# A scratch memset of GpSimd in front of its waits for TensorE, in a two-layer graph network

## The chip, the cores and the metric

One NeuronCore of a Trainium2 chip runs the whole program in one launch. The metric is device time in microseconds (us); three executions were timed. Each gather is an indirect DMA that GpSimd issues itself: it makes the descriptors of 128 rows, and the DMA engines then fetch them.

## The reference, cut to what matters

Two layers of message passing run over the same 400,000 edges (sorted by destination) of 12,500 nodes with 32 features. The first makes a weight matrix for each edge with a small network, multiplies it with the features of the source node and sums by destination; the second is an attention with a softmax over the edges of each destination. Each ends with a residual and a layer norm.

```python
x = silu(edge_radial @ W1 + b1); x = silu(x @ W2 + b2); tpw = x @ W3 + b3
...
m0 = ALPHA * (einsum('eu,euw->ew', hs_e * sh0[:, None], W00) + ...)
agg = segment_sum(messages, dst, num_segments=n_atoms) / sqrt(AVG_NEI)
...
e = s_src[src] + s_dst[dst]; e = where(e >= 0, e, LEAKY_SLOPE * e)
ex = exp(e - segment_max(e, dst)[dst]); alpha = ex / segment_sum(ex, dst)[dst]
out = segment_sum(h[src] * alpha[:, None], dst)
...
x = _layernorm(x + _L0_gnn_ref(...)); x = _layernorm(x + _L1_gnn_ref(...))
```

## The kernel before, in words

Each of the 128 partitions holds 3125 consecutive edges, so an edge tile is one edge of each partition. Every engine has its own program, written out by hand, and the engines meet only in semaphores.

**Stage 0** (first layer) goes through 131 iterations of 24 tiles, in four groups `k` of six tiles. TensorE runs the edge network of a group: `layer1` (L581), `layer2` (L585) and `layer3` (L595), with ScalarE's Silu between them (L679 after `layer1`, L685 after `layer2`). VectorE multiplies the result in PSUM with the gathered rows (L953, L962), reduces, and scans along the edges. The rows of the source nodes come into `rows` by GpSimd's gathers, one for each tile: six in groups 0 and 2, five in groups 1 and 3. The sixth tile of groups 1 and 3 is found by TensorE itself: `find_tile` (L604) multiplies a one-hot matrix that ScalarE makes (L707, L710) with the node features, 14 matmuls in one run, and VectorE picks the row (L1053). In the first 101 iterations GpSimd makes one gather more (`gather_dst_row`), for a search of segment ends.

`gather_again` sets when the gathers of a group begin. It waits for `tpw_used` (VectorE has used the rows of the group four before), and then for TensorE: for `tpw_ready` (`layer3` of two groups before) in even groups, for `layers_done` (a `layer1`) in odd ones.

**Stage 1** (second layer) goes through 125 blocks of 25 tiles. GpSimd gathers 17 of them from `table` into `ring` (double buffered), TensorE finds the other eight (`find_rows`, L662, 14 matmuls for each tile, one of eight PSUM banks after the other), and VectorE makes the one-hot matrices (L1253, 14 instructions in a block), picks (L1268, L1276) and does the softmax scans. `gather_block` waits for `found_ready`, TensorE's count of found tiles, in front of gathers 0, 4, 8 and 12, so GpSimd keeps step with TensorE; the hazard itself is covered by `ring_used`.

Between the stages GpSimd gathers one row for each node and scatters the attention scores; those parts have no wait for TensorE. A helper records every gather, so all of them stand at L475.

Of the kernel before, what the change touches and what calls it, by code (L numbers as in the profile page):

```python
# [13 lines left out]
P = 128  # L14
# [8 lines left out]
SLOTS = 4  # L23
# [29 lines left out]
GT1 = BT - PT  # L53
# [17 lines left out]
assert XROWS * 2 >= ITERS + 3 and BX % 2 == 0 and BX <= 512 and FIRST_FOUND == 2  # L71
BLOCK_STEPS = 6
PART = 6
PACE, LAG = 4, 2
BIG = 1.0e30
EPS = 1e-5


def build(nc, x, x_wide, x_t, src, src_pe, src_rows, src_pex, src_rowsx, dst, dst_firsts, dst_edges, sh, radial_t, w1, b1, w2, b2, w3, b3, w_self,
# [17 lines left out]
    with ExitStack() as ctx:  # L97
        def sb(name, shape, dt=F32):
            return ctx.enter_context(nc.sbuf_tensor(name, shape, dt))
# [4 lines left out]
        def sem(name):  # L104
            return ctx.enter_context(nc.semaphore(name))
# [78 lines left out]
        firsts_less = sb("firsts_less", [P, SEARCHES + 1])  # L184
        half_firsts = sb("half_firsts", [P, 1])
        row_i = sb("row_i", [P, 1], I32)
        rows_all = [sb(f"rows_all{i}", [P, NJ + 1]) for i in range(2)]
        cnt_all = sb("cnt_all", [P, SEARCHES])
        upto = [sb(f"upto{i}", [P, NJ + 1]) for i in range(2)]
# [138 lines left out]
        run_ready, run_stored = sem("run_ready"), [sem(f"run_stored{i}") for i in range(2)]  # L328

        decay_ready = sem("decay_ready")  # L330
        added, scanned1 = sem("added"), sem("scanned1")

        def rows_until(it):
# [138 lines left out]
        @block.gpsimd  # L472
        def _(pool):
            def gather(dest, source, index):
                return pool.indirect_dma_start(out=dest, out_offset=None, in_=source,  # L475
                                               in_offset=bass.IndirectOffsetOnAxis(ap=index, axis=0))

            def scatter(dest, source, index):
                return pool.indirect_dma_start(out=dest, in_=source, in_offset=None,
                                               out_offset=bass.IndirectOffsetOnAxis(ap=index, axis=0),  # L480
                                               bounds_check=E - 1, oob_is_err=False)

            def gather_tiles(m, k, all_tiles):
                for t in range(GT if all_tiles or k % HALF == 0 else GT - 1):
                    gather(rows[:, k, t, :], x_wide[:, :], idx[:, m, k * GT + t:k * GT + t + 1])\
                        .then_inc(rows_in[k // HALF], 16)

            def gather_again(it, k, m, loads, all_tiles=False):
                pool.wait_ge(tpw_used, it * SLOTS + k - 1)
                if k % HALF == 0:  # L490
                    pool.wait_ge(tpw_ready, it * SLOTS + k - 1)
                else:
                    pool.wait_ge(layers_done, it * SLOTS + k)
                if k == 0:
                    pool.wait_ge(idx_in[m], loads * 16 + 16)
                pool.nop(nofuse=True)
                gather_tiles(m, k, all_tiles)

            def gather_pair(pair, searching):
                for m in range(2):  # L500
                    for k in range(SLOTS):
                        gather_again(pair * 2 + m, k, m, pair)
                    if searching:
                        gather_dst_row(pair * 2 + m)

            def gather_dst_row(it):
                pool.wait_ge(row_ready, it + 1)
                pool.nop(nofuse=True)
                gather(dst_row[:, :], dst_rows[:, :], row_i[:, :]).then_inc(dst_row_in, 16)

            def gather_block(b, pair, k):
                pool.wait_ge(ring_used, b + 1)
                pool.wait_ge(idx1_in[k], pair * 16 + 16)
                pool.nop(nofuse=True)
                for t in range(GT1):
                    if t % PACE == 0 and t < GT1 - 1:
                        pool.wait_ge(found_ready, b * PT + PT + t // PACE * 2 - LAG)
                        pool.nop(nofuse=True)
                    gather(ring[:, k, t, :], table[:, :], idx1[:, k, t:t + 1]).then_inc(ring_in[k], 16)

            def patch(scan, width, layer):

                gather(edge_row[:, 0:width], scan[:, :], first_i[:, :]).then_inc(edge_row_in, 16)
                pool.wait_ge(edge_new_ready, layer + 1)
                scatter(scan[:, :], edge_new[:, 0:width], first_i[:, :]).then_inc(edge_row_out, 16)
                pool.wait_ge(edge_row_out, 16 * (layer + 1))

            def gather_nodes(agg, scan, layer):
                for j in range(NJ):
                    gather(agg[:, j, :], scan[:, :], end_i[:, j:j + 1])\  # L530
                        .then_inc(batch_in[layer][j // BJ], 16)


            pool.wait_ge(idx_in[0], 16)
            for k in range(SLOTS):
                gather_tiles(0, k, True)
            gather_dst_row(0)
            for k in range(SLOTS):
                gather_again(1, k, 1, 0, True)
            gather_dst_row(1)  # L540
            with pool.Fori(FIRST_FOUND // 2, SEARCHES // 2) as pair:
                gather_pair(pair, True)
            for k in range(SLOTS):
                gather_again(SEARCHES - 1, k, 0, SEARCHES // 2)
            gather_dst_row(SEARCHES - 1)
            for k in range(SLOTS):
                gather_again(SEARCHES, k, 1, SEARCHES // 2)
            with pool.Fori(SEARCHES // 2 + 1, ITERS // 2) as pair:
                gather_pair(pair, False)
            gather_again(ITERS, 0, 0, ITERS // 2, True)  # L550
            pool.memset(ident[:, :], 0.0).then_inc(ident_base, 1)
            pool.wait_ge(ident_base, 1)
            pool.affine_select(out=ident[:, :], in_=ident[:, :], compare_op=ALU.not_equal, fill=1.0,
                               base=0, pattern=[[-1, P]], channel_multiplier=1).then_inc(ident_ready, 1)
            pool.wait_ge(masks_ready, 1)
            pool.wait_ge(sums_stored[0], 16 * (ITERS // 2 + 2))
            pool.wait_ge(sums_stored[1], 16 * (ITERS // 2 + 1))
            patch(scan0, D, 0)
            pool.wait_ge(nodes_ready, 1)
            gather_nodes(agg0, scan0, 0)  # L560
            pool.wait_ge(starts_zeroed, 16)
            for j in range(NJ):
                if j % BJ == 0:
                    pool.wait_ge(h1_ready, j // BJ + 1)
                scatter(starts[:, :], tval[:, j:j + 1], start_i[:, j:j + 1]).then_inc(starts_out, 16)
            pool.wait_ge(table_out, 16 * NBATCH)
            with pool.Fori(0, PAIRS) as pair:
                for k in range(2):
                    gather_block(pair * 2 + k, pair, k)
            gather_block(BLOCKS - 1, PAIRS, 0)  # L570
            pool.wait_ge(run_stored[0], 16 * (PAIRS + 2))
            pool.wait_ge(run_stored[1], 16 * (PAIRS + 1))
            patch(scan1, SW, 1)
            gather_nodes(agg1, scan1, 1)
# [263 lines left out]
        def _(dve):  # L838
            done = [0]

            def link(ins):

                done[0] += 1
                ins.then_inc(vec_step, 1)
                dve.wait_ge(vec_step, done[0])
# [273 lines left out]
            link(dve.tensor_tensor(chain_r[:, :], chain_r[:, :], cont_r[:, :], ALU.mult))  # L1119
            dve.tensor_scalar(contpen_r[:, :], cont_r[:, :], BIG, -BIG, ALU.mult, ALU.add)  # L1120
            link(dve.tensor_scalar(chainpen_r[:, :], chain_r[:, :], BIG, -BIG, ALU.mult, ALU.add))
            link(dve.tensor_scalar(prod_f[:, 0:T], dstf[:, :], dstf[:, 0:1], 0.0, ALU.is_equal, ALU.add,
# [70 lines left out]
            link(last)  # L1193
            link(dve.tensor_scalar(pen, keep[:, :], BIG, -BIG, ALU.mult, ALU.add))

# [46 lines left out]
            link(dve.memset(msgs_f[:, 0:3 * TW * BT], 0.0))  # L1242
            link(dve.memset(run[:, 0, 0, SW - 1:SW], -BIG))  # L1243
            dve.sem_inc(row0_ready, 1)
# [36 lines left out]
            def softmax_block(b, pair, k):  # L1281
# [38 lines left out]
                dve.wait_ge(added, b + 1)  # L1320
                for f in range(0, TW, PART):
                    part = slice(f * BT, min(f + PART, TW) * BT)
                    ins = dve.tensor_tensor_scan(got_f[k][:, part], decay_f[:, part], acc_f[:, part], 0.0,
# [21 lines left out]
            link(dve.tensor_copy(val, hid[0:TW, 1, 0:P]))  # L1345
            link(dve.tensor_tensor_scan(cum, chainpen_r[:, :], mx, -BIG, ALU.add, ALU.max))
            link(dve.memset(old[:, 0:1], -BIG))
            link(dve.tensor_tensor(old[:, 1:P], cum[:, 0:P - 1], chainpen_r[:, 1:P], ALU.add))
# [109 lines left out]
```

## Time and profile before

| | us |
|---|---|
| timed, median of 3 | 7906.93 (7906.14 to 7907.43) |
| profiled execution, span (nothing else of it is recorded, so it stands for its own time) | 8423.6 |
| TensorE busy, weight loads beside it | 6705.5, 5191.3 |
| VectorE busy | 6512.7 |
| ScalarE busy | 2820.1 |
| GpSimd busy | 5375.5 |

The profiled execution is 516.7 us longer than the median. Busy time counts the work of an engine and not its waits. A row of the trace that names "remote" as releaser is a wait whose end the profile can't put down to an instruction, and in the chain such time is called "another core or an unknown queue"; there is one core here, so no other core is meant.

### The profile page before, as it was taken

The numbers are of one execution on the slowest core, as the hardware profiler recorded it, in microseconds if no ns is written. First come the engines' busy times: TensorE is split into PE (matmuls) and PEld (weight loads), VectorE is DVE, ScalarE is ACT, GpSimd is POOL, SyncE is SP. The second block draws the span as 40 slices with busy tenths as digits, with TensorE's granted clock in tenths as the row PEclk, the third lists the DMA queues.
The fourth block names the chain that finished last, engine by engine and source line by source line (L and its number), as shares of the span: only waits on it lengthen the run. The fifth ranks groups of instructions, "written<-read, shape, count | busy, mean of one in ns | idle before, by whom it ended". The sixth has DMA issues, their size and how long they took to land.

```text
span 8423.6 us, 93644 instructions
## 1 busy us (share of the span) xinstructions
PE 6705.5 (80%) x26126; PEld 5191.3 (62%) x26126; DVE 6512.7 (77%) x11130; ACT 2820.1 (33%) x4982; POOL 5375.5 (64%) x5400
## 2 busy tenths in 40 slices
PE   6777777777777777777777508999999999999992
PEld 4555555555555555555555407888888888888881
DVE  7888877888878787888787537878787788787874
ACT  4555555555545545544444201111111111111110
POOL 5666666666656666666565566666666666666666
PEclk8888888888888888888888659999999999999996
DMA  2222122222222211211111202222222222222221
GB/s 62 42 41 42 40 41 42 42 42 41 41 39 42 41 41 38 42 39 35 34 33 32 48 18 47 50 51 48 48 53 48 48 48 53 48 48 53 48 48 27
DMA packets 318658, 363.23 MB, mean 43 GB/s; under 512 B 157447, under 2 KB 259511, under 8 KB 317963
## 3 DMA queue, kind: packets, MB, share of 16 engines
q0 software_dynamic: 175840, 136.07, 12.2%
q1 hardware_dynamic: 142794, 226.94, 8.4%
q14 instruction: 19, 0.15, 0.0%
q8 instruction: 5, 0.08, 0.0%
HBM read 251.38 MB, written 111.20 MB: 43 GB/s over the span
## 4 chain that ended last, share of the span: by engine, by line
PE 59%; issue 16%; another core or an unknown queue 9%; DVE 8%; ACT 6%; POOL 1%; DMA 1%; ACTq 0%; DVEq 0%; SPq 0%; POOLq 0%
PE tpw L662 26%; PE tpw L595 12%; PE hid L662 8%; PE hid L604 4%; PE hid L585 4%; PE hid L581 4%; ACT early L685 2%; ACT nearx L707 1%; POOL msgs L475 1%; ACT hid L679 1%; DVE early L974 1%; DVE prod L962 1%; DVE msgs L1023 1%; DVE prod L953 1%
## 5 line engine op out<-in xcount | busy, mean ns | idle before, releaser
L475 POOL DMA_INDIRECT early<-in_x_wide,idx x2870 | 2803.5, 977 | 1793.9 <-issue 1724.5
L475 POOL DMA_INDIRECT prod<-table,idx x2125 | 2180.5, 1026 | 1023.1 <-issue 597.1
L662 PE MATMUL tpw<-highs,hot 128*128 128x462 f32 x5250 | 1993.8, 380 | 78.1 <-issue 62.1
L662 PE MATMUL tpw<-lows,hot 128*128 128x462 f32 x5250 | 1979.3, 377 | 50.9 <-issue 50.3
L595 PE MATMUL tpw<-w3s,early 128*128 128x256 f32 x6252 | 1842.4, 455 | 6.9 <-issue 6.9
L595 PEld LDWEIGHTS tpw<-w3s,early 128*128 128x128 f32 x6252 | 1384.4, 229 | 575.5 <-issue 341.9
L662 PEld LDWEIGHTS tpw<-highs,hot 128*128 128x128 f32 x5250 | 1007.2, 192 | 234.7 <-issue 107.0
L662 PEld LDWEIGHTS tpw<-lows,hot 128*128 128x128 f32 x5250 | 1002.1, 191 | 186.1 <-issue 75.4
L685 ACT ACTIVATE early<-hid,b2s 64x384 f32<-64x384 f32 x1042 | 601.5, 577 | 1008.9 <-PE hid L585 570.1
L581 PE MATMUL hid<-early,w1s 16*128 16x384 f32 x1044 | 546.3, 607 | 485.3 <-ACT early L685 410.0
L585 PE MATMUL hid<-hid,w2s 128*128 128x384 f32 x1042 | 499.2, 563 | 500.2 <-ACT hid L679 274.0
L604 PE MATMUL hid<-x_highs,hotx 128*128 128x448 f32 x1792 | 770.2, 430 | 116.5 <-DVE pickedx L1053 114.1
L815 ACT ACTIVATE big<-diff 128x25 f32<-128x25 f32 x125 | 28.1, 225 | 2384.9 <-DVE diff L1303 1018.0
L935 DVE TENSOR_TENSOR bprod<-hv,sh 128x288 f32<-128x288 f32 (+1 forms) x261 | 121.8, 467 | 891.9 <-ACT hv L698 582.5
L1253 DVE TENSOR_SCALAR hot<-big,bases 128x512 fp32r<-128x512 f32 x1764 | 725.1, 482 | 0.2 <-DVE prod L1243 0.2
L953 DVE TENSOR_TENSOR prod<-tpw,early 128x1152 f32<-128x1152 f32 x521 | 700.3, 1344 | 24.3 <-remote 24.1
L604 PE MATMUL hid<-x_lows,hotx 128*128 128x448 f32 x1792 | 700.5, 391 | 0.0
L962 DVE TENSOR_TENSOR prod<-tpw,hv 128x1152 f32<-128x1152 f32 x521 | 700.1, 1344 | 0.0
L1268 DVE TENSOR_TENSOR prod<-tpw,mask 128x462 f32<-128x462 f32 x750 | 467.6, 637 | 274.7 <-remote 158.3
L662 PE MATMUL hid<-highs,hot 128*128 128x462 f32 x1750 | 656.7, 375 | 9.8 <-issue 9.7
L662 PE MATMUL hid<-lows,hot 128*128 128x462 f32 x1750 | 652.6, 373 | 7.5 <-issue 7.4
L581 PEld LDWEIGHTS hid<-early,w1s 16*128 16x128 f32 x1044 | 170.9, 204 | 737.4 <-issue 476.7
(186 smaller groups left out, 8729.0 us busy)
## 6 DMA issues: line engine op xcount, KB each, us to landing
big<-qrows SPq DMA_DIRECT2D x126, 512.0 KB
scan<-prod SPq DMA_DIRECT2D x125, 425.0 KB
scan<-sums SPq DMA_DIRECT2D x130, 384.0 KB
early<-in_x_wide,idx POOLq DMA_INDIRECT x2870
prod<-table,idx POOLq DMA_INDIRECT x2125
qbx<-qx SPq DMA_DIRECT2D x131, 128.0 KB
early<-in_radial_t SPq DMA_DIRECT2D x262, 48.0 KB
sh<-in_sh SPq DMA_DIRECT2D x131, 48.0 KB
```

Of the source, the lines that this page charges most:

```text
L475: return pool.indirect_dma_start(out=dest, out_offset=None, in_=source, in_offset=bass.IndirectOffsetOnAxis(ap=index, axis=0))
L581: pe.matmul(hid[:, 0, 0:HC], w1s[:, :], rad[:, k, :], start=True, stop=True).then_inc(layers_done, 1)
L585: pe.matmul(hid[:, 0, 0:HC], w2s[:, :], hid1[:, :], start=True, stop=True).then_inc(layer2_done, 1)
L595: mm = pe.matmul(tpw_v(b)[:, t, :], hid2[:, b, at:at + P], w3s[:, :], start=True, stop=True)
L604: mm = pe.matmul(hid[:, 1, 0:BX], hotx[m][:, g, h * P:(h + 1) * P], x_split(s, g), start=g == 0 and s == 0, stop=g == NBATCH - 1 and s == ...
L662: mm = pe.matmul(found[i][:, 0:BC], hot(c)[:, g, at:at + P], split(s, g), start=g == 0 and s == 0, stop=g == NBATCH - 1 and s == SPLITS - 1)
L685: ins = act.activation(hid2[0:HR, b, half * HC:(half + 1) * HC], hid[units, 0, 0:HC], ACT.Silu, bias=b2s[units, :])
L935: dve.tensor_tensor(bprod[:, 0:tiles, :, :], hv[:, h, 0:tiles, :].rearrange("p t (i u) -> p t i u", i=3), sh1.rearrange("p o i t -> p (o t ...
L953: dve.tensor_tensor(prod_a[b].rearrange("p (t w u) -> p t w u", t=GT, w=MUL), w[:, :, 0:3 * MUL * MUL].rearrange("p t (w u) -> p t w u", w ...
L962: dve.tensor_tensor(prod_b[b].rearrange("p (t i w u) -> p t i w u", t=GT, i=3, w=MUL), w[:, :, 3 * MUL * MUL:].rearrange("p t (w u) -> p t ...
L1253: ins = dve.tensor_scalar(hot(c)[:, g, :], qb[k][:, first_tile * P:end_tile * P], slot_of[:, g:g + 1], None, ALU.is_equal)
L1268: dve.tensor_tensor(picked[i % 2], found[i][:, 0:BC].rearrange("p (w a) -> p w a", a=BJ), mask[:, k, i:i + 1, :].to_broadcast([P, TW, BJ]) ...
```

## The change

A helper `pause` is added to GpSimd's program. It clears the first columns of a scratch tile by a memset that increments a semaphore when it is done, and then waits for that semaphore. It stands in front of every wait for TensorE: four times in an iteration of stage 0 (1000 columns) and four times in a block of stage 1 (700 columns). No wait and no gather is taken away or moved to another place.

```diff
+PAUSE, PAUSE1 = 1000, 700
 PACE, LAG = 4, 2
+QUIETS = GT1 // PACE
...
+        paused = sb("paused", [P, PAUSE])
...
+        quiet, quiet1 = sem("quiet"), sem("quiet1")
...
+            def pause(columns, signal, count):
+                pool.memset(paused[:, 0:columns], 0.0).then_inc(signal, 1)
+                pool.wait_ge(signal, count)
+
...
             def gather_again(it, k, m, loads, all_tiles=False):
+                pause(PAUSE, quiet, (it - 1) * SLOTS + k + 1)
                 pool.wait_ge(tpw_used, it * SLOTS + k - 1)
                 if k % HALF == 0:
                     pool.wait_ge(tpw_ready, it * SLOTS + k - 1)
...
                 for t in range(GT1):
                     if t % PACE == 0 and t < GT1 - 1:
+                        pause(PAUSE1, quiet1, b * QUIETS + t // PACE + 1)
                         pool.wait_ge(found_ready, b * PT + PT + t // PACE * 2 - LAG)
```

GpSimd's program (POOL) in the loop of stage 0 of the kernel before, from the first instruction behind the gathers of group 0 to the gathers of group 2 (`early<-in_x_wide,idx` is a gather into `rows`):

```order
L493 REGISTER_ALU [waits tpw_used]
L475 DMA early<-in_x_wide,idx 128x48 [waits layers_done]
L475 DMA early<-in_x_wide,idx 128x48 x4
L475 DMA early<-in_x_wide,idx 128x48 [waits tpw_used,tpw_ready]
L475 DMA early<-in_x_wide,idx 128x48 x5
```

The same place of the changed kernel, whose lines stand some lines further down:

```order
L488 MEMSET paused 128x1000
L489 REGISTER_ALU
L502 REGISTER_ALU [waits tpw_used,quiet]
L479 DMA early<-in_x_wide,idx 128x48 [waits layers_done]
L479 DMA early<-in_x_wide,idx 128x48 x4
L488 MEMSET paused 128x1000
L489 REGISTER_ALU
L479 DMA early<-in_x_wide,idx 128x48 [waits tpw_ready,quiet,tpw_used]
L479 DMA early<-in_x_wide,idx 128x48 x5
```

Each group of gathers now has a memset ahead of it, and GpSimd's program goes on to the wait for TensorE only when that memset, and so every gather queued ahead of it, is through the engine.

GpSimd's program in the loop of stage 1 of the kernel before, gathers 4 to 11 of a block (`prod<-table,idx` is a gather into `ring`):

```order
L517 REGISTER_ALU
L475 DMA prod<-table,idx 128x33 [waits found_ready]
L475 DMA prod<-table,idx 128x33 x3
L517 REGISTER_ALU
L475 DMA prod<-table,idx 128x33 [waits found_ready]
L475 DMA prod<-table,idx 128x33 x3
```

The same gathers of the changed kernel:

```order
L488 MEMSET paused 128x700
L489 REGISTER_ALU
L527 REGISTER_ALU [waits quiet1]
L479 DMA prod<-table,idx 128x33 [waits found_ready]
L479 DMA prod<-table,idx 128x33 x3
L488 MEMSET paused 128x700
L489 REGISTER_ALU
L527 REGISTER_ALU [waits quiet1]
L479 DMA prod<-table,idx 128x33 [waits found_ready]
L479 DMA prod<-table,idx 128x33 x3
```

Here too nothing changes its place; every fourth gather has a memset and a wait for it ahead. The programs of the other engines hold the same instructions in the same order as before.

## Rows read from the trace of the kernel before

**Rows 1.** The page: the chain that ended last, by engine and line.

```profile
PE 59%; issue 16%; another core or an unknown queue 9%; DVE 8%; ACT 6%; POOL 1%; DMA 1%; ACTq 0%; DVEq 0%; SPq 0%; POOLq 0%
```

**Rows 2.** Two stages by windows: us, then busy (count) of each engine, clock, DMA share.

```profile
100.00:4676.00 4576.00, 3522.30 (x11644) 2415.55 (x11643) 3687.63 (x4569) 2302.48 (x4290) 2815.48 (x2886) 0.87 0.20 39
5051.00:8254.00 3203.00, 3040.56 (x13999) 2664.33 (x14000) 2564.51 (x6121) 445.90 (x557) 2180.16 (x2125) 0.98 0.23 49
```

**Rows 3.** GpSimd's groups: count | busy us, mean ns | idle before, releasers.

```profile
L475 POOL DMA_INDIRECT early<-in_x_wide,idx x2870 | 2803.5, 977 | 1793.9 <-issue 1724.5 <-PE hid L581 31.1 <-DVE prod L962 19.0
L475 POOL DMA_INDIRECT prod<-table,idx x2125 | 2180.5, 1026 | 1023.1 <-issue 597.1 <-remote 185.1 <-PE tpw L662 181.6
L475 POOL DMA_INDIRECT dst_row<-in_dst,row_i x101 | 95.8, 949 | 30.8 <-issue 30.8
L551 POOL MEMSET ident<- 128x128 f32 x1 | 0.2, 219 | 0.0
L1449 POOL MEMSET const-float32-1.0<- 128x1 f32 x1 | 0.1, 106 | 0.0
```

**Rows 4.** Stage 0 in order of time: start, length, engine, instruction [idle before].

```profile
2008.48 0.95 POOL L475 DMA_INDIRECT early<-in_x_wide,idx  x1 [0.31 <-issue]
2009.73 0.95 POOL L475 DMA_INDIRECT early<-in_x_wide,idx  x1 [0.30 <-issue]
2010.43 0.37 PE L604 MATMUL hid<-x_lows,hotx 128*128 128x448 f32 x1
2010.73 0.91 PE L581 MATMUL hid<-early,w1s 16*128 16x384 f32 x2
2013.61 0.95 POOL L475 DMA_INDIRECT early<-in_x_wide,idx  x1 [0.30 <-issue]
2016.55 0.58 ACT L679 ACTIVATE hid<-hid,b1s 128x384 f32<-128x384 f32 x1 [7.43 <-remote]
2017.19 0.91 PE L585 MATMUL hid<-hid,w2s 128*128 128x384 f32 x2 [2.76 <-ACT hid L679]
2017.41 0.95 POOL L475 DMA_INDIRECT early<-in_x_wide,idx  x1 [2.85 <-issue]
```

**Rows 5.** The next such place, half an iteration on.

```profile
2031.60 0.95 POOL L475 DMA_INDIRECT dst_row<-in_dst,row_i  x1 [0.31 <-issue]
2034.46 0.58 ACT L679 ACTIVATE hid<-hid,b1s 128x384 f32<-128x384 f32 x1 [1.40 <-remote]
2036.09 0.95 POOL L475 DMA_INDIRECT early<-in_x_wide,idx  x1 [3.54 <-issue]
```

**Rows 6.** Waits of the whole span: us in total, times, longest.

```profile
ACT hid L679 <- remote: 703.7, 135, 7.8
DVE prod L1268 <- remote: 239.3, 92, 7.3
```

**Rows 7.** Stage 1 in order of time, around one wait of GpSimd and VectorE.

```profile
6006.66 0.94 POOL L475 DMA_INDIRECT prod<-table,idx  x1 [0.30 <-issue]
6009.48 0.64 DVE L1268 TENSOR_TENSOR prod<-tpw,mask 128x462 f32<-128x462 f32 x1 [2.90 <-remote]
6010.26 0.95 POOL L475 DMA_INDIRECT prod<-table,idx  x1 [2.66 <-remote]
6013.00 2.93 DVE L1253 TENSOR_SCALAR hot<-big,bases 128x512 fp32r<-128x512 f32 x7
6014.01 1.25 POOL L475 DMA_INDIRECT prod<-table,idx  x1 [0.30 <-issue]
```

**Rows 8.** GpSimd's memset behind a gather, at the end of stage 0.

```profile
4723.50 0.95 POOL L475 DMA_INDIRECT early<-in_x_wide,idx  x1 [0.31 <-issue]
4724.45 0.22 POOL L551 MEMSET ident<- 128x128 f32 x1
```

**Rows 9.** VectorE's one-hot instructions of stage 1, all together.

```profile
L1253 DVE TENSOR_SCALAR hot<-big,bases 128x512 fp32r<-128x512 f32 x1764 | 725.1, 482 | 0.2 <-DVE prod L1243 0.2
```

## The prediction

> **What bounds the kernel now.** I began with the page's chain [rows 1]: TensorE holds 59% of the span, and 9%, some 758 us, is time for which the profile names nobody. The windows of the two stages [rows 2] say where to look: in stage 0 no engine is full (VectorE 3687.63 us of 4576, TensorE 3522.30, GpSimd 2815.48), in stage 1 TensorE is nearly full (3040.56 of 3203).
>
> GpSimd's busy time flatters it, because each gather also has about 0.30 us ahead of it in which the engine does nothing else. Its groups [rows 3] give the true figure. In stage 0 its gathers take 2803.5 + 95.8 us and sit idle 1793.9 + 30.8 us, together 4724.0 us for 131 iterations: 36.06 us each. Of these, 22.13 us are gathers and (2870 + 101)/131 = 22.68 of them cost 0.30 us each, 6.80 us; so 28.93 us is what GpSimd needs without a wait. In stage 1, (2180.5 + 1023.1)/125 = 25.63 us is a block; 17.44 us of gathers and 17 x 0.30 = 5.10 us make 22.54 us. GpSimd waits 7.1 us in an iteration, but only 3.1 us in a block.
>
> The time without a name is visible in order of time [rows 4]. TensorE's last find matmul starts at 2010.43 and its `layer1` (L581) at 2010.73, to be over at 2011.64; yet ScalarE's L679, which needs only that, starts at 2016.55, and TensorE's own `layer2` follows it. GpSimd's gathers ran without a break until 2014.56, and the release came about 1.9 us later. Half an iteration on [rows 5] the last gather ends at 2032.55 and ScalarE goes on at 2034.46, again 1.9 us later. So after a dense run of TensorE its semaphores seem to be held until GpSimd has been quiet for some 1.9 us. ScalarE lost 703.7 us in 135 such waits, 5.2 us each, and VectorE 239.3 us [rows 6]. In stage 1 the like is seen at 6009.48 [rows 7], 1.9 us behind a gather that ended at 6007.60, but TensorE has eight banks and mostly works on.
>
> **What the change adds.** Nothing is taken away, and no DMA is moved past another; the wait queued behind each memset holds up only GpSimd's own gathers, and behind them ScalarE's copy of the rows in stage 0 and VectorE's softmax in stage 1.
>
> The memset: no row has one of 700 or 1000 columns. The nearest are 106 ns for one column and 219 ns for 128 [rows 3], 0.89 ns for each further column, so 0.73 us for 700 and 1.00 us for 1000. It starts the moment the gather before it ends, 4724.45 [rows 8]. Bounds: if the 219 ns were nearly all fixed, 0.22 us; if they grew with the columns, 1.20 and 1.71 us.
>
> What comes behind it: until now GpSimd's program ran ahead, took up the next wait while gathers were still queued, and a wait that was over cost nothing beyond the 0.30 us. Now it can't look before the engine is empty. How long a gather takes to start after a release is seen in stage 1 [rows 7]: VectorE went on at 6009.48, GpSimd's gather started at 6010.26, both released by TensorE's count: 0.78 us. A pause is then 0.73 + 0.78 = 1.51 us between two gathers in stage 1 and 1.78 us in stage 0, 1.21 and 1.48 us more than the 0.30.
>
> **Stage 1:** 22.54 + 4 x 1.21 = 27.38 us is now GpSimd's shortest block, against 25.63. The pauses fit into the waits but for 1.75 us. TensorE's finds, VectorE's picks and the holds can't bring a block under what GpSimd needs, since `ring` is only two blocks deep: 125 x 1.75 = +219 us. (Bounds: a memset of 0.22 us makes 25.34 us a block, at best -36 us; one of 1.20 us 29.26 us, +454 us.)
>
> **Stage 0:** 28.93 + 4 x 1.48 = 34.86 us, against 36.06. The two pauses in even groups lie in waits that are there already [rows 4]: 2.85 us at 2017.41. The two in odd groups come on top, but they also leave GpSimd quiet for 1.78 us in the middle of a run of 11 or 12 gathers, about as long as a hold needs to end. If every hold ends there, an iteration can come down to GpSimd's 34.86 us, -157 us; if none does, the wait in the even group shrinks by what the odd one added, and nothing changes. I take the middle, -79 us. (Bounds: with a memset of 0.22 us GpSimd needs 31.73 us and stands in nobody's way; then half of ScalarE's 703.7 us, -352 us, since the longest run of gathers is halved. With 1.71 us it needs 37.69 us, +214 us.)
>
> **Sum,** against the profiled execution: 8423.6 + 219 - 79 = 8564 us, a factor 1.0166. The median is 6.1% under that execution, and nothing in the page says which rows are too long, so I take the factor: 7906.93 x 1.0166 = **8038 us**. The bounds make 8036 and 9092 there, 7543 and 8534 here.
>
> On the memset, the Trainium skill has a rule that speaks against the change ("SBUF — State Buffer", "Who interferes with whom"): GpSimd shares one pair of SBUF ports with VectorE; an instruction of VectorE that uses both read ports, which a `tensor_scalar` can, and an instruction of GpSimd exclude each other for their whole length, and who starts first wins. By that rule the trace agrees at least one way: a gather that started during the one-hot run took 1.25 us instead of 0.95 [rows 7]. What it would do to VectorE is a rival below.
>
> **The rivals.** First, VectorE is locked out by the memsets. The one-hot instructions take 725.1/125 = 5.8 us of a block [rows 9], 23% of it. Four memsets of 0.73 us that each meet one with that chance and hold VectorE for their length cost 0.67 us a block, 84 us in all: 8648, or 8117 us here. Against it: VectorE has slack in stage 1 (2564.51 of 3203 us). The rule of the Trainium skill that stands behind this is the one named above.
>
> Second, the kernel gets faster. GpSimd's rows are too long, and gathers are shorter when nothing is recorded. The 516.7 us between the two executions would be 0.10 us for each of the 5096 gathers. With p for the period of a gather, GpSimd needs 496 + 131 x (22.68 p + 5.92) + 125 x (17 p + 4.84) = 1877 + 5096 p us, where 496 us is the rest of the span (8423.6 - 4724.0 - 3203.6). That is under 7907 when p is below 1.18 us; the rows have 1.30 us. From there the pauses cost nothing in stage 1 and the holds end earlier in stage 0: -157 us, 8267, or 7760 us here, and 7577 if half of ScalarE's waits go. For it: the holds end only when GpSimd is quiet, so shorter runs are just what they need.
>
> Third, nothing changes. The even waits shrink by what the odd pauses add, and stage 1 has just the room: 7907 us.
>
> Fourth, it gets far slower. The holds belong to the profiled execution alone, so the timed one is already the shorter by them, and GpSimd's rows hold there: 496 + 131 x 34.86 + 125 x 27.38 = 8485 us.
>
> **How the numbers follow.** Forecast 0.40 (its own range 7940 to 8180 us); locked out 0.03; far slower 0.07; faster 0.38; no change 0.12. The range leaves out the far end of "faster" and half of "far slower", some 0.15: 7680 to 8430 us. A measurement of this kernel tells about 0.2% from no change: faster 0.38, same 0.12, slower 0.50.
>
> **What would show it.** Memsets of about 1.00 and 0.73 us and gaps between gathers of 1.8 and 1.5 us at the pauses. In stage 1: GpSimd without any other wait, a block of 27.4 us, and TensorE idle where it was full. In stage 0: ScalarE's waits without a name fewer or shorter than 135 of 5.2 us, a period of 35 to 36 us. The prediction is wrong if stage 1 gets no longer (then the period of a gather or the 0.78 us is too large here) or if the iterations of stage 0 lose more than 1.2 us.

## The result, and the profile after

The changed kernel takes 8565.9 us (8562.9 to 8568.5, four runs) against 7906.9 us: 659 us or 8.3% longer, ratio 1.0833 (95% interval 1.0820 to 1.0847). The forecast of 8038 us had the sign, but a fifth of the size (131 us), and its range ended at 8430. The execution whose trace stands ahead of the prediction was disturbed: every later execution of the kernel before took 7904 to 7910 us, and a second profile of it (the first experiment) spans 7904.6 us where the first spans 8423.6.

Span and mean granted clock of the changed kernel's profiled execution:

```profile
core 0: 8560.8 us, clock 0.892
```

Its chain, against [rows 1], has GpSimd up from 1% to 27% and TensorE down from 59%, and the 9% without a name are gone:

```profile
PE 29%; POOL 27%; issue 22%; DVE 11%; DMA 6%; ACT 4%; DVEq 1%; POOLq 0%; ACTq 0%; SPq 0%
```

The two stages by windows, as [rows 2]; stage 1 is now the 3425 us from 4971. TensorE works on the same tiles in 3114 of 3425 us at a clock of 0.95, and is no longer full:

```profile
100.00:4676.00 4576.00, 3330.01 (x11729) 2342.29 (x11730) 3716.60 (x4609) 2319.14 (x4319) 3329.56 (x3420) 0.89 0.17 40
4971.00:8396.00 3425.00, 3113.65 (x14002) 2732.95 (x14002) 2581.19 (x6131) 446.62 (x557) 2502.53 (x2624) 0.95 0.19 46
```

GpSimd's groups, shapes kept apart, answer to [rows 3]. The gathers cost what they did (982 against 977 ns, 1014 against 1026), and 841.6 us of memsets have come in:

```profile
L479 POOL DMA_INDIRECT early<-in_x_wide,idx x2870 | 2817.1, 982 | 1237.0 <-issue 708.0 <-POOL paused L488 205.1 <-DVE prod L972 177.6
L479 POOL DMA_INDIRECT prod<-table,idx x2125 | 2154.8, 1014 | 923.0 <-issue 495.2 <-POOL paused L488 336.5 <-PE tpw L672 87.9
L488 POOL MEMSET paused<- 128x1000 f32 x517 | 491.2, 950 | 0.2
L488 POOL MEMSET paused<- 128x700 f32 x500 | 350.4, 701 | 0.2
L479 POOL DMA_INDIRECT dst_row<-in_dst,row_i x101 | 95.5, 946 | 30.8 <-issue 30.8
```

From these, stage 1 is (2154.8 + 350.4 + 923.0)/125 = 27.43 us a block, and stage 0 (2817.1 + 491.2 + 95.5 + 1237.0 + 30.8)/131 = 35.66 us an iteration. From the first gather of a stage to the end of its last the two are 27.40 and 35.63; the comparisons below use that measure throughout. One pause of stage 1 in order of time, against [rows 7]: the memset begins as the gather before it ends, and the next gather follows 0.83 us behind it, 1.53 us between two gathers that were 0.30 apart.

```profile
6006.11 0.94 POOL L479 DMA_INDIRECT prod<-table,idx  x1 [0.30 <-issue]
6007.05 0.70 POOL L488 MEMSET paused<- 128x700 f32 x1
6008.58 0.97 POOL L479 DMA_INDIRECT prod<-table,idx  x1 [0.83 <-POOL paused L488]
6009.85 0.94 POOL L479 DMA_INDIRECT prod<-table,idx  x1 [0.30 <-issue]
```

Three waits of the whole span (total us, times, longest), beside [rows 6]. ScalarE's wait for `layer1` has its releaser's name again; TensorE waits for one-hot matrices 120 times in the 125 blocks; and ScalarE's copy of the rows (L708) waits for the gathers' data, once in an iteration. The last line will matter most.

```profile
ACT hid L689 <- PE hid L591: 456.3, 259, 3.0
PE tpw L672 <- DVE hot L1263: 283.1, 120, 11.6
ACT hv L708 <- DMA early<-in_x_wide,idx: 230.8, 132, 4.3
```

### The profile page after: what moved, and what is told of

Its sections match the earlier page's. It is cut to its first block, busy times and chain, and to the rows that moved or that the text cites. A ratio compares the mean times of both kernels' runs of the same rounds, so it can differ in the third digit from the quotient of the medians.

```text
span 8560.8 us, 95796 instructions
## 1 busy us (share of the span) xinstructions
PE 6554.4 (77%) x26126; PEld 5162.1 (60%) x26126; DVE 6521.2 (76%) x11130; ACT 2821.0 (33%) x4982; POOL 6203.5 (72%) x6417
## 4 chain that ended last, share of the span: by engine, by line
PE 29%; POOL 27%; issue 22%; DVE 11%; DMA 6%; ACT 4%; DVEq 1%; POOLq 0%; ACTq 0%; SPq 0%
POOL prod L479 12%; PE tpw L672 11%; POOL early L479 9%; PE hid L614 8%; PE tpw L605 6%; DMA early<-in_x_wide,idx 4%; POOL paused L488 3%; PE hid L595 3%; POOL msgs L479 2%; PE hid L591 2%; DVE hot L1263 1%; ACT nearx L717 1%; DVE prod L1286 1%; DVE pickedx L1063 1%; POOL starts L483 1%
## 5 line engine op out<-in xcount | busy, mean ns | idle before, releaser
L479 POOL DMA_INDIRECT early<-in_x_wide,idx x2870 | 2817.1, 982 | 1237.0 <-issue 708.0
L479 POOL DMA_INDIRECT prod<-table,idx x2125 | 2154.8, 1014 | 923.0 <-issue 495.2
L672 PE MATMUL tpw<-highs,hot 128*128 128x462 f32 x5250 | 2056.6, 392 | 283.1 <-DVE hot L1263 283.1
L672 PE MATMUL tpw<-lows,hot 128*128 128x462 f32 x5250 | 2029.8, 387 | 0.0
L605 PE MATMUL tpw<-w3s,early 128*128 128x256 f32 x6252 | 1553.3, 400 | 16.0 <-DVE prod L972 12.4
L605 PEld LDWEIGHTS tpw<-w3s,early 128*128 128x128 f32 x6252 | 1184.2, 196 | 459.9 <-issue 186.5
L595 PE MATMUL hid<-hid,w2s 128*128 128x384 f32 x1042 | 540.0, 605 | 765.9 <-ACT hid L689 765.9
L614 PE MATMUL hid<-x_highs,hotx 128*128 128x448 f32 x1792 | 859.0, 479 | 140.3 <-DVE pickedx L1063 140.3
L488 POOL MEMSET paused<- 128x1000 f32 (+1 forms) x1017 | 841.6, 828 | 0.4
L945 DVE TENSOR_TENSOR bprod<-hv,sh 128x288 f32<-128x288 f32 (+1 forms) x261 | 119.6, 458 | 866.8 <-ACT hv L708 822.4
L614 PE MATMUL hid<-x_lows,hotx 128*128 128x448 f32 x1792 | 760.3, 424 | 0.0
L591 PE MATMUL hid<-early,w1s 16*128 16x384 f32 x1044 | 475.7, 535 | 358.0 <-ACT early L695 348.4
L595 PEld LDWEIGHTS hid<-hid,w2s 128*128 128x128 f32 x1042 | 205.3, 219 | 869.2 <-ACT hid L689 854.0
L1263 DVE TENSOR_SCALAR hot<-big,bases 128x512 fp32r<-128x512 f32 x1764 | 727.6, 485 | 0.2 <-DVE prod L1253 0.2
```

Of the source, the lines that this page charges most:

```text
L488: pool.memset(paused[:, 0:columns], 0.0).then_inc(signal, 1)
L591: pe.matmul(hid[:, 0, 0:HC], w1s[:, :], rad[:, k, :], start=True, stop=True).then_inc(layers_done, 1)
L595: pe.matmul(hid[:, 0, 0:HC], w2s[:, :], hid1[:, :], start=True, stop=True).then_inc(layer2_done, 1)
L605: mm = pe.matmul(tpw_v(b)[:, t, :], hid2[:, b, at:at + P], w3s[:, :], start=True, stop=True)
L614: mm = pe.matmul(hid[:, 1, 0:BX], hotx[m][:, g, h * P:(h + 1) * P], x_split(s, g), start=g == 0 and s == 0, stop=g == NBATCH - 1 and s == ...
L672: mm = pe.matmul(found[i][:, 0:BC], hot(c)[:, g, at:at + P], split(s, g), start=g == 0 and s == 0, stop=g == NBATCH - 1 and s == SPLITS - 1)
```

## The experiments

Times are medians, each against the kernel before on the same chip (7906.4 to 7908.2 us). The first theory was that the late semaphore updates of TensorE belong to every profiled execution, and that GpSimd's sum of gathers and pauses ("the floor") sets the time. Runs e1 and e10 overturned its two halves.

**e1, the kernel before again.** No edit.

> The kernel before, unchanged, with a second profile. Theory (holds): TensorE's late semaphore updates come from the profiled execution alone, so the new profile is again far longer than the time (span 8300 to 8500 us, ScalarE's L679 again 100 or more waits without a name), and the time stays 7907. Rival (accident): the profiled execution of before was one odd run; the new span is within 1% of 7907 us and its rows give an iteration of about 34 and a block of about 24 us.

It took 7908.26 us in ten runs, and its profiled execution spans 7904.6. So the rival holds: the first profile was an accident, and recording costs nothing that these times show. Its rows: the chain, groups, and then waits.

```profile
PE 57%; DVE 20%; issue 13%; ACT 4%; POOL 4%; DMA 1%; DVEq 0%; ACTq 0%; SPq 0%; POOLq 0%
```

```profile
L475 POOL DMA_INDIRECT early<-in_x_wide,idx x2870 | 2816.6, 981 | 1508.9 <-issue 1438.9 <-DVE prod L962 37.8 <-PE hid L581 23.1
L475 POOL DMA_INDIRECT prod<-table,idx x2125 | 2160.7, 1017 | 819.4 <-issue 649.6 <-PE tpw L662 169.8
```

```profile
ACT hid L679 <- PE hid L581: 429.1, 261, 3.0
ACT hv L698 <- DMA early<-in_x_wide,idx: 29.2, 58, 2.8
```

The gathers are as long as in [rows 3]; the idle time ahead of them is 285 and 204 us less. ScalarE's 703.7 us of waits without a name [rows 6] aren't there, nor is any other such wait. An iteration is 33.97 us and not 36.04, a block 23.84 and not 25.63: 131 x 2.07 + 125 x 1.79 = 495 of the 519 us between the two spans. In stage 1 TensorE is full, 2951.74 of 2979 us (window from 4752, columns as in [rows 2]):

```profile
4752.00:7731.00 2979.00, 2951.74 (x13979) 2632.40 (x13980) 2554.09 (x6116) 447.08 (x557) 2159.87 (x2125) 0.99 0.24 53
```

**e2 and e3, one stage each.** The change with the pause of the other stage left out:

```diff
 e2:
-                        pause(PAUSE1, quiet1, b * QUIETS + t // PACE + 1)
 e3:
-                pause(PAUSE, quiet, (it - 1) * SLOTS + k + 1)
```

> Pauses in stage 0 alone. Theory (the timed kernel before already runs at the shortest iterations and blocks that the trace of before shows, 33.7 and 23.9 us: 496 + 131 x 33.7 + 125 x 23.9 = 7898): with an iteration of 35.66 us as in the changed kernel's profile, 7907 + 131 x 1.96 = 8164 us. Rival (the prediction's own step): in stage 0 the pauses end holds and pay for themselves, so the time is at or under 7907 (7830), and the whole loss of 659 us lies in stage 1.

> Pauses in stage 1 alone. Theory: a block of 27.42 us in place of 23.9, 7907 + 125 x 3.52 = 8347 us. Rival (the whole loss is in stage 1): 8566 to 8640 us. A second rival (costs as counted against the profiled rows of before): 7907 + 125 x 1.75 = 8126 us.

Measured: 8128.4 us (+222.0) and 8356.9 us (+450.5); together 672.5, against 659 for both. Stage 0 loses, too, so the prediction's gain there is gone. Both come out of e1's rows: 131 x (35.67 - 33.97) = 223 us, 125 x (27.49 - 23.84) = 456 us.

**e4, one column.**

```diff
-PAUSE, PAUSE1 = 1000, 700
+PAUSE, PAUSE1 = 1, 1
```

> The memsets have one column (0.1 us) in place of 1000 and 700; the wait on the memset stays. Theory (a pause costs its memset plus 0.83 us to the next gather, 0.30 of which were there anyway): a block is 22.54 + 4 x 0.63 = 25.06 us, 1.16 over 23.9, and an iteration 28.93 + 4 x 0.6 = 31.3, under 33.7, so nothing in stage 0: 7907 + 125 x 1.16 = 8052 us. Rival (a short pause fits into waits that are there): 7907 within 20 us. Second rival (losing the look-ahead is what costs, the length of the memset is not): above 8400 us.

8107.7 us (+201.3), all of it in stage 1: an iteration stays at 33.99 us, a block is 25.46 (a memset of 117 ns, then the same 0.83 us). The theory had 25.06, as it left out gathers that were longer (1034 ns) and a gap of 0.97 us at the third pause of a block.

**e5, the wait moved behind the gathers.** The memsets stay; the program may look ahead over them:

```diff
-            def pause(columns, signal, count):
+            def pause(columns, signal):
                 pool.memset(paused[:, 0:columns], 0.0).then_inc(signal, 1)
-                pool.wait_ge(signal, count)
...
                 gather_tiles(m, k, all_tiles)
+                pool.wait_ge(quiet, (it - 1) * SLOTS + k + 1)
+                pool.nop(nofuse=True)
```

and likewise behind every fourth gather of a block.

> Memsets of 1000 and 700 columns as in the changed kernel, but the wait for each stands behind the gathers that follow it, so GpSimd's program can look ahead again. Theory (a pause costs its memset, and 0.53 us more only because the program can't run ahead): gaps behind a memset fall from 0.83 to 0.30 us; a block is 22.54 + 4 x 0.70 = 25.3 us, 1.5 over the 23.84 of the second profile of before, an iteration 28.93 + 4 x 0.95 = 32.7, under its 33.98: 7907 + 125 x 1.5 = 8095 us. Rival (the engine restarts slowly behind a memset, look-ahead or not): 8566 us. Second rival (stage 0 loses as much as with the waits): 7907 + 188 + 220 = 8315 us.

8079.1 us (+170.9). The gap behind a memset is 0.16 us instead of 0.83, shorter even than the 0.30 between two gathers:

```profile
6000.18 0.94 POOL L479 DMA_INDIRECT prod<-table,idx  x1 [0.30 <-issue]
6001.11 0.71 POOL L488 MEMSET paused<- 128x700 f32 x1
6001.98 0.95 POOL L479 DMA_INDIRECT prod<-table,idx  x1 [0.16 <-POOL paused L488]
```

A block is 25.05 us, an iteration 34.16. So in the changed kernel 0.67 us of each pause comes from the wait on the memset, which forbids GpSimd's program to look ahead.

**e6 and e7, the kernel before without waits for TensorE.** Left out are the four waits for `found_ready` in a block (e6), and those for `tpw_ready` and `layers_done` (e7):

```diff
 e6:
-                    if t % PACE == 0 and t < GT1 - 1:
-                        pool.wait_ge(found_ready, b * PT + PT + t // PACE * 2 - LAG)
-                        pool.nop(nofuse=True)
 e7:
-                if k % HALF == 0:
-                    pool.wait_ge(tpw_ready, it * SLOTS + k - 1)
-                else:
-                    pool.wait_ge(layers_done, it * SLOTS + k)
```

> The kernel before without GpSimd's four waits for found_ready in a block; only ring_used holds the gathers back. Theory (a block of before is TensorE's eight tiles, GpSimd's 22.54 us fit into it): no change, 7907 within 20 us. Rival (the waits keep the gathers from meeting VectorE's one-hot run and so are worth something): a block 0.5 us longer or more, 7970 us or above. Second rival (these waits are themselves a cost): 7880 us or below.

> The kernel before without GpSimd's waits for tpw_ready and layers_done in stage 0; tpw_used still keeps a gather from overwriting rows in use. Theory (an iteration of 33.98 us is set by the chain of TensorE, ScalarE and VectorE, and GpSimd, with 28.93, only waits for it): no change, 7907 within 20 us. Rival (rows come late to ScalarE because of these waits): down towards GpSimd's 28.93, 7600 to 7850 us. Second rival (gathers that start earlier meet VectorE's work): 7950 us or above.

7907.3 and 7904.2 us, ratios 0.9999 (0.9990 to 1.0009) and 0.9995 (0.9985 to 1.0005). The waits in front of which the pauses stand neither cost nor bring anything measurable. In e7 the gathers of groups 0 and 1 are through 9.81 us ahead of ScalarE's copy of their rows (1.68 us in e1, means over stage 0), and an iteration is as long as before: the kernel before doesn't wait for its gathers there.

**e8 and e10, where the pauses of stage 0 stand.** Stage 0 alone, as e2, in the even groups only (e8) or in all but group 0 (e10):

```diff
 e8:
+                if k % HALF == 0:
+                    pause(PAUSE, quiet, (it - 1) * HALF + k // HALF + 1)
 e10:
+                if k:
+                    pause(PAUSE, quiet, (it - 1) * (SLOTS - 1) + k)
```

> Pauses of 1000 columns in stage 0 alone, and only in the even groups (two in an iteration). Theory (GpSimd waits some 5 us in an iteration of 33.98 us, and two pauses take 2 x 1.5 = 3.0 us of that): no change, 7907 within 20 us. Rival (each pause delays the chain by its own length, as half of the 222 us that four cost): 8018 us. Second rival (it fits, but the wait that stays is no longer looked ahead to: 0.5 us in each iteration): 7972 us.

> Stage 0 alone, with pauses of 1000 columns in groups 1, 2 and 3, none in group 0, where GpSimd waits longest. Theory (floor): 28.93 + 3 x 1.45 = 33.28 us is still under 33.98, so no change, 7907 within 20 us. Rival (the 0.9 us of waits per iteration that the changed kernel keeps are there as soon as GpSimd is close to full): 34.2 us an iteration, 7935 to 7950 us. Second rival (three quarters of what four cost): 8073 us.

e8 took 7907.5 us, no change (ratio 0.9990 to 1.0009). e10 took 8110.9 us (+204.4), which no theory had: GpSimd's sum of 33.28 us is under 33.98, and yet three pauses cost nearly what four do. So not the sum decides in stage 0, but a place.

**e9, longer memsets.**

```diff
-PAUSE, PAUSE1 = 1000, 700
+PAUSE, PAUSE1 = 1300, 1200
```

> Longer memsets: 1300 columns in stage 0 and 1200 in stage 1, 0.25 and 0.42 us more by the line through 0.117, 0.701 and 0.950 us for 1, 700 and 1000 columns. Theory (GpSimd sets the time of both stages in the changed kernel): every further 0.1 us of a pause is paid in full, 131 x 4 x 0.25 + 125 x 4 x 0.42 = 131 + 208 = 339 us over 8566: 8905 us. Rival (stage 0 still has 0.9 us of waits in an iteration which take up the longer pauses): 8905 - 118 = 8787 us. Second rival (longer memsets also hold up VectorE): above 8950 us, with VectorE's instructions longer.

8813.3 us, 247 over the changed kernel. Stage 1 is as the theory had it: a block of 29.07 us, 1.67 more, which is 4 x 0.417 (1118 against 701 ns). Stage 0 isn't: 35.91 us, 0.28 more and not 1.0, about one pause's 0.25.

**e11 and e12, the place.** The place is seen in the changed kernel's chain in order of time (start, length, what); one turn of it:

```profile
2049.93 2.80 PE tpw L605 x12
2052.76 0.72 issue
2053.48 0.95 POOL early L479
...
2060.68 0.96 POOL paused L488
2061.76 0.72 issue
2062.49 0.95 POOL early L479
...
2067.82 2.33 DMA early<-in_x_wide,idx
2070.26 0.45 ACT hv L708
2070.85 0.11 DVE bprod L945
...
2074.12 1.87 issue
2076.00 0.50 ACT nearx L717
...
2077.98 0.59 ACT hid L689
2078.62 1.65 PE hid L595 x2
2080.26 3.89 PE hid L614 x14
2084.16 0.84 PE hid L591 x2
2084.99 2.79 PE tpw L605 x12
```

It is a loop of one iteration. TensorE's `layer3` (L605) releases the six gathers of group 0; group 1's pause and five gathers follow; their data land; ScalarE copies the rows of both groups at once (L708); VectorE multiplies and scans; ScalarE, which takes its work in order, makes the next one-hot rows (L717) and `hid` (L689); TensorE goes through `layer2`, a find and `layer1` to the next `layer3`. Of the four pauses only group 1's lies inside as a whole; group 0's can only delay the first gather behind the release. The table has the mean of each part of that loop over the iterations between 300 and 3400 us of each trace (86 to 91 of them): from the end of `layer3` to group 0's first gather; gathers of groups 0 and 1; from their end to ScalarE's copy; to VectorE's L935 (L945 after); to the next release.

| us | release | gathers | to copy | to VectorE | to release | iteration |
|---|---|---|---|---|---|---|
| before (e1) | 0.90 | 13.75 | 1.68 | 0.75 | 17.06 | 34.13 |
| e4, one column | 0.85 | 14.08 | 1.57 | 0.59 | 17.04 | 34.14 |
| e5, late wait | 0.85 | 14.26 | 1.60 | 0.59 | 16.87 | 34.17 |
| e8, groups 0, 2 | 0.85 | 13.55 | 1.75 | 0.85 | 17.14 | 34.13 |
| e10, groups 1, 2, 3 | 0.84 | 15.24 | 1.60 | 0.59 | 17.45 | 35.72 |
| changed kernel | 1.05 | 15.30 | 1.52 | 0.59 | 17.38 | 35.84 |
| e9, longer | 1.22 | 15.41 | 1.60 | 0.59 | 17.34 | 36.16 |

Round any loop the parts add up to the period, so the first row doesn't say that this loop sets the iteration before the change, and it doesn't. Between 300 and 3400 us the gathers of rows and their landings are 22% of the changed kernel's chain and about half a per cent of e1's, which runs through TensorE, ScalarE and VectorE, and e7 left the loop's first link out without an effect. Before, the loop runs beside that other path with a little to spare, the 0.32 us by which "to copy" and "to VectorE" shrink from e1 to the changed kernel. The 0.33 us that e4 adds to the gathers fits into it; a whole pause doesn't.

The last two runs put the pause inside the loop alone, and everywhere but there:

```diff
 e11:
+                if k == 1:
+                    pause(PAUSE, quiet, it)
 e12:
+                if k != 1:
+                    pause(PAUSE, quiet, (it - 1) * (SLOTS - 1) + max(k, 1))
```

> Stage 0 alone, one pause of 1000 columns in an iteration, in front of group 1. New theory (a loop: TensorE's layer3 releases the gathers of group 0, those of group 1 follow, their rows land, ScalarE copies, VectorE scans, ScalarE makes the next one-hot rows, TensorE comes to the next layer3; in the second profile of before 0.90 + 13.75 + 1.68 + 0.75 + 17.06 = 34.13 us, as long as the iteration; only group 1's pause lies in it): one pause costs nearly what four do, 8080 to 8125 us. Rival (floor: only the sum of what GpSimd does in an iteration counts): 7907 within 20 us. Second rival (a quarter of what four cost): 7962 us.

> Stage 0 alone, pauses of 1000 columns in groups 0, 2 and 3, none in group 1. New theory (the loop): no change, 7907 within 20 us, and 27 at most for the 0.2 us by which a release is taken up later in group 0. Rival (any pause in an odd group, since rows of groups 1 and 3 both end a half): 8080 us or above. Second rival (three quarters of what four cost): 8073 us.

One pause costs 172.6 us (8079.0), three cost 7.2 (7913.6; ratio 1.0009, 0.9999 to 1.0018). That the loop sets the iteration once group 1's pause lies in it stands; the sum is refuted by e11 as by e10, and "any odd group" by e12. ScalarE's wait for the rows' data, 29.2 us in e1, shows it from the other end. In e11:

```profile
ACT hv L709 <- DMA early<-in_x_wide,idx: 195.1, 132, 2.7
```

and in e12:

```profile
ACT hv L709 <- DMA early<-in_x_wide,idx: 11.3, 13, 2.1
```

In e11's loop the parts are 0.84, 15.24, 1.52, 0.59 and 17.32 us, in e12's 0.84, 13.55, 1.76, 0.85 and 17.14. The two runs together are 42 us short of e2's 222: once the loop sets the time, the other pauses cost something, too. Group 0's shows in a later start behind the release (1.05 us in the changed kernel, 0.84 in e11); where the rest comes from was not pinned down. No run points to a version that beats the kernel before.

## Why the prediction was wrong, by its steps

**The baseline and the factor: the step that failed.** "The median is 6.1% under that execution, and nothing in the page says which rows are too long, so I take the factor". The rows that were too long were, first of all, those of the waits, in just the two stages that the pauses stand in: e1 has the same gathers, VectorE and ScalarE are as busy as in the first profile within 0.3% (6493.4 and 2821.5 us), and the stages are 495 us shorter. (TensorE is 394 us less busy, most of it in the matmuls of `layer3`, 391 ns each and not 455.) The prediction had looked at these waits closely (a release 1.9 us behind the last gather, 703.7 us without a name [rows 4 to 6]) and took them for part of the kernel. Time that GpSimd and others spent waiting in that execution was then counted as room for the pauses, 1.79 us in a block and 2.07 in an iteration, and the timed kernel doesn't have that room. Against the profiled execution the sum was 8564 us; the changed kernel spans 8560.8. No factor belonged on it, as the pauses, and not the waits, set the time after. That the sum comes so close is in part chance, as stage 0's share of it shows below.

**The pause.** Memsets of 0.73 and 1.00 us forecast, 0.70 and 0.95 measured; the next gather 0.78 us behind a release forecast, 0.83 us measured. That these 0.78 us come from the lost look-ahead, e5 bears out.

**Stage 1.** 27.38 us a block forecast, 27.40 measured, GpSimd without another wait, TensorE idle: right, and e9 confirms that there each tenth of a pause is paid in full. Only the 25.63 us it was set against was wrong; against 23.84 the same step gives +443 us, and e3 measured +450.5. The Trainium skill ("Perfetto Trace Analysis", "Identifying the Most-Contended Engine") ranks engines by the share of time in which they are busy, TensorE's weight loads in place of its matmuls. Here the measurement differs: in stage 1 of the changed kernel the weight loads are at 2733 of 3425 us and GpSimd at 2503, and GpSimd sets the time, because its gaps belong to its cycle.

**Stage 0.** "The two pauses in even groups lie in waits that are there already" was right (e8). "The two in odd groups come on top" was half right: one does, that of group 1 (e11, e12). The middle value of -79 us was wrong in its reason: there are no holds to be ended, with or without pauses. GpSimd's sum of 34.86 us was the wrong measure, too: what counts is the loop of the gathers with the other engines. The iteration is 34.13 us before; the pause adds 1.55 us to the loop's gathers (13.75 to 15.30), a release taken up later 0.15, the way from VectorE to the next release 0.32, and the 0.32 that the loop had to spare comes off. That makes 1.70 us an iteration, 223 us, and e2 measured 222.0. That 35.46 us (36.06 less 0.60) was near the 35.63 measured is chance.

**The rivals.** "Far slower" was the nearest, 8485 us at a chance of 0.07: timed executions without the holds, as it supposed, though it laid them to recording, which e1 refutes. It is 81 us short: it has 34.86 us for an iteration of stage 0, where the loop makes 35.63. "Faster" supposed gathers that are shorter when nothing is recorded; the recorded gathers of e1 are those of a 7906 us execution. "Locked out" is seen, at a price near nothing: the one-hot instructions took 727.6 us instead of 722.9 in e1, and the next section has it larger. "No change" holds for e8 and e12 alone.

**What would show it.** The memsets, the gaps and the block of 27.4 us were as announced. That ScalarE's unnamed waits would become fewer or shorter came true, and proves nothing, since e1 has none either. Of its two signs of being wrong the second came: against e1 an iteration of stage 0 loses 1.7 us, more than 1.2.

What put TensorE's updates late in that first profiled execution stays open; it didn't come back in any of 13 further profiles, and no run was made that could force it.

## What to carry to other kernels

When a profiled execution is several per cent longer than the timed ones, take a second profile before any sum, and distrust first the waits whose releaser has no name; don't spread the difference over all rows by a factor. A delay on an engine that isn't full is free or paid in full depending on its place: draw the loops of releases through one iteration, and ask in which of them the delay lies and how much that loop has to spare (here one pause cost 173 us, and three others without it 7). The sum of a loop's parts doesn't tell, as it is the period for every loop; the chain does, and a run with one link left out. A wait on an engine's own last instruction costs more than the instruction, as it takes away the look-ahead over the next wait.

## What the hardware showed that I hadn't expected

**A memset and VectorE's one-hot instruction exclude each other.** In e9 the groups of the two longer memsets and of the one-hot instructions, against 485 ns for these in the changed kernel:

```profile
L488 POOL MEMSET paused<- 128x1300 f32 x517 | 620.5, 1200 | 0.2
L488 POOL MEMSET paused<- 128x1200 f32 x500 | 559.2, 1118 | 0.2
L1263 DVE TENSOR_SCALAR hot<-big,bases 128x512 fp32r<-128x512 f32 x1764 | 884.6, 569 | 0.2 <-DVE prod L1253 0.2
```

247 of the 1764 overlap a memset and take 1.15 us on average, the others 0.47. One place in order of time: seven of them take 3.94 us, against 2.93 in [rows 7], and the memset its usual 1.11.

```profile
5650.69 3.94 DVE L1263 TENSOR_SCALAR hot<-big,bases 128x512 fp32r<-128x512 f32 x7
5650.86 1.11 POOL L488 MEMSET paused<- 128x1200 f32 x1
```

In the changed kernel 61 overlap, for some 7 us in all. The Trainium skill's rule ("SBUF — State Buffer", "Who interferes with whom") that the shared ports are held for a whole instruction agrees in that the lost time is that of the memset. Who issued first can't be read off these rows: in 122 of the 247 the one-hot instruction's record begins ahead of the memset's, 0.17 us on average, and it takes 1.57 us, so it waits the memset out; a recorded start need not be the moment at which the ports are taken. It cost e9 no time, as GpSimd set the block: 1.67 us longer, just the memsets.

**TensorE's clock took a share.** In each iteration one find of 14 matmuls follows an idle time of TensorE. In the changed kernel its first matmuls take 0.57 us and the later ones 0.36:

```profile
2078.62 1.65 PE L595 MATMUL hid<-hid,w2s 128*128 128x384 f32 x2 [5.97 <-ACT hid L689]
2080.81 0.57 PE L614 MATMUL hid<-x_highs,hotx 128*128 128x448 f32 x1
2083.20 0.36 PE L614 MATMUL hid<-x_highs,hotx 128*128 128x448 f32 x1
```

The granted clock is 0.50 while the first of them run and 1.00 behind them, 1.2 and 2.4 GHz (columns as in [rows 2]):

```profile
2080.81:2081.40 0.59, 0.59 (x3) 0.55 (x2) 0.59 (x2) 0.58 (x2) 0.55 (x1) 0.50 0.23 36
2082.50:2084.16 1.66, 1.66 (x10) 1.27 (x8) 1.66 (x4) 1.61 (x5) 1.35 (x2) 1.00 0.12 20
```

Between 300 and 3400 us TensorE, ahead of the `layer2` in front of that find, is idle for 4.87 us on average in e1 and 5.97 in the changed kernel. The find takes 4.76 and 5.06 us, 3.17 and 3.83 us of it at the low clock; the other find of the iteration takes 3.05 us in both. So 0.3 of the 1.7 us that an iteration lost came from TensorE itself. That the longer idle time is the reason isn't shown: in the changed kernel half of these finds take 4.65 us and half 5.47, and about 6 us of idle time lie ahead of both. In stage 1 the granted clock went from 0.99 to 0.95, at no cost, since GpSimd is slower still. TensorE waits 283.1 us for one-hot matrices in the changed kernel; in e4, with 173.4 us of such waits, its clock in stage 1 is 0.99.
